# Cross attention's projections in three rounded products, with their parts, first tokens and mask made while the scan ends

## The diff under test

- The tail of `scan_attention` and its last four chunks make the parts of the context and of the keys', queries' and values' weights: ACT rounds 12 pieces of 128x512 (3 after each of the chunks 12 to 15: 8 of the context, 4 of the keys' weights), then 8 more for queries and values after the scan; DVE makes the context's low parts, POOL those of the keys' and the queries' weights; the values' low part is made by POOL at the start of cross attention.
- The first half of x1 (512 tokens) is loaded back during the scan's chunks (`xh`), and its layernorm is done at the scan's end by DVE and POOL. The mask is loaded there too. The last projection tile gets a bank of its own (`grad`).
- Cross attention's 24 products take three fp32r matmuls per 128 rows of K in place of one float32 matmul: 12 matmuls each. The transposed tokens are kept in two parts (ACT high, DVE low).
- The order: PE starts with the transposes of the first half; the products are two keys, the first query (third), six keys, a query, eight values, six queries. The row units begin after the seventh product: two after each of products 7 to 14, 16 and 17, one after each of 18 to 23. The keys of feature tile 1 are loaded after the last product (the place of `ks[1]` holds weights until then), the queries of tile 1 after the last value.
- The identity matrix is kept from the scan.

```
+        def y_bank(k):
+
+            return ps_y[:, :] if k < TILES - 1 else grad[:, 0, :]
...
+        KT, WIDTH = DIM // P, ctx_parts[0].shape[-1]
+        PARTED = [(ahead[0], ctx_parts, t, slice(h * WIDTH // 2, (h + 1) * WIDTH // 2)) for t in range(KT) for h in range(2)]
+        PARTED += [(ahead[1], wk_parts, t, slice(0, DIM)) for t in range(KT)]
+        CONTEXT = 2 * KT
+        PARTS_FROM = NCH - 4
...
+                if k == XT:
+                    sp.wait_ge(o_mm, NQ * 3 * NCH // 4)
+                    for r in range(2):
+                        sp.wait_ge(x1_stored[r], 16 * XT // 2)
+                    sp.dma_start(xh[:, :, :], x1[0:XT * P, :].rearrange("(u p) d -> p u d", p=P)).then_inc(xh_in, 16)
+                    sp.dma_start(mask_s[:, :], mask[0, :].unsqueeze(0).broadcast_to([P, S])).then_inc(mask_in, 16)
...
+            def weights_low(of, parts, first):
+                for t in range(KT):
+                    pool.wait_ge(parts_hi, first + t + 1)
+                hi, lo = parts
+                pool.tensor_tensor(lo[:, :, :], of[:, :, :], hi[:, :, :].bitcast(F32), ALU.subtract).then_inc(parts_set, 1)
+
+            weights_low(ahead[1], wk_parts, CONTEXT)
+            pool.wait_ge(ln_chain, 3)
+            pool.tensor_tensor(rstd[:, :], var_eps[:, :], neghalf[:, :], ALU.pow).then_inc(rstd_set, 1)
+            weights_low(ahead[3], wq_parts, CONTEXT + KT)
...
-            for k in range((NCH - 4) // 2, TILES):
-                residual(k)
+            for i, (of, (hi, lo), t, n) in enumerate(PARTED[:CONTEXT]):
+                dve.wait_ge(parts_hi, i + 1)
+                dve.tensor_tensor(lo[:, t, n], of[:, t, n], hi[:, t, n].bitcast(F32), ALU.subtract).then_inc(parts_set, 1)
+                if i == CONTEXT - 3:
+                    residual(TILES - 2)
+            dve.wait_ge(xh_in, 16)
+            moments_of(dve, 0, lambda u: xh[:, u, :], XT, DIM, stats, moments, mean[:, :], var_eps[:, :], stats_set, ln_chain)
+            residual(TILES - 1)
+            dve.wait_ge(rstd_set, 1)
+            for u in range(XT):
+                i = dve.tensor_scalar(xh[:, u, :], xh[:, u, :], mean[:, u:u + 1], rstd[:, u:u + 1], ALU.subtract, ALU.mult)
+            i.then_inc(xn_set, 1)
+            dve.wait_ge(xn_set, 1)
...
+            def parts_high(pieces):
+                for of, (hi, _), t, n in pieces:
+                    act.wait_ge(ahead_in, 16 * len(ahead))
+                    act.activation(hi[:, t, n], of[:, t, n], ACT.Copy).then_inc(parts_hi, 1)
...
+                if PARTS_FROM <= c < NCH:
+                    parts_high(PARTED[3 * (c - PARTS_FROM):3 * (c - PARTS_FROM + 1)])
+            for of, (hi, _) in ((ahead[3], wq_parts), (ahead[2], wv_parts)):
+                for t in range(KT):
+                    act.activation(hi[:, t, :], of[:, t, :], ACT.Copy).then_inc(parts_hi, 1)
+            act.wait_ge(parts_set, CONTEXT + 2)
...
+                    wait(pe, x1_set, k if k < TILES - 1 else k - 1)
+                    if k == TILES - 1:
+                        pe.wait_ge(w_set, LEARNING)
+                i = pe.matmul(y_bank(k), o_s[:, k % OB, j, :], wo_s[:, j // 2, j % 2, :], start=j == 0, stop=j == NJ - 1)
...
-    PRODUCTS = ([("k", t, h) for t in range(NTILE) for h in range(NG)] + [("q", 0, h) for h in range(NG)]
-                + [("v", i, 0) for i in range(KB)] + [("q", t, h) for t in range(1, NTILE) for h in range(NG)])
-    UNITS_AFTER = (0, 0, 3, 3, 3, 3, 2, 2)
+    PRODUCTS = ([("k", 0, 0), ("k", 0, 1), ("q", 0, 0)] + [("k", t, h) for t in range(1, NTILE) for h in range(NG)]
+                + [("q", 0, 1)] + [("v", i, 0) for i in range(KB)] + [("q", t, h) for t in range(1, NTILE) for h in range(NG)])
+    SECOND_HALF_AT, TURN_AT = 6, 14
+    UNITS_AFTER = {**{i: (0, 2) for i in range(6, 14)}, **{i: (1, 2 if i < 17 else 1) for i in range(15, 23)}}
...
-            sp.dma_start(mask_i[:, :], mask[0, :].unsqueeze(0).broadcast_to([P, S])).then_inc(m_in, 16)
+            sp.dma_start(xin[:, :, :], x1[0, QH:S, :].rearrange("(u p) d -> p u d", p=P)).then_inc(x_in, 16)
             sp.dma_start(bk_s[:, :], bk).then_inc(consts_in, 16)
-            for g in range(NG):
-                sp.dma_start(xin[:, g, :, :], x1[0, g * QH:(g + 1) * QH, :].rearrange("(u p) d -> p u d", p=P)
-                             ).then_inc(x_in[g], 16)
             for of, from_ in ((bq_s, bq), (bv_s, bv.unsqueeze(0).broadcast_to([P, DIM]))):
                 sp.dma_start(of[:, :], from_).then_inc(others_in, 16)
+            stores(range(2))
+            load_keys(0, first_in)
+            stores(range(2, 3))
+            load_queries(0, 0, first_in)
             sp.wait_ge(rows_set, 1)
-            for i in range(QSLOTS):
-                constant_query_rows(i)
-                constant_key_rows(i)
-            stores(range(6))
-            load_keys(0, first_in)
-            stores(range(6, 9))
-            load_queries(0, 0, first_in)
-            stores(range(9, 10))
+            constant_query_rows(0)
+            constant_key_rows(0)
+            stores(range(3, 10))
             load_queries(0, 1, second_in)
-            load_keys(1, k_in[1])
-            stores(range(10, 11))
             maximum_rows(0)
-            stores(range(11, 12))
+            stores(range(10, 12))
+            sp.wait_ge(out_mm, 10 + KB)
             for half in range(NG):
                 load_queries(1, half, q_in[1])
-            stores(range(12, len(JOBS)))
+            stores(range(12, len(JOBS) - 1))
+            sp.wait_ge(out_mm, len(PRODUCTS))
+            load_keys(1, k_in[1])
+            constant_key_rows(1)
+            constant_query_rows(1)
+            stores(range(len(JOBS) - 1, len(JOBS)))
...
-            pool.memset(ident[:, :], 0.0).then_inc(consts_set, 1)
             pool.memset(neghalf[:, :], -0.5).then_inc(consts_set, 1)
             pool.memset(ones[:, :], 1.0).then_inc(consts_set, 1)
-            pool.wait_ge(consts_set, 3)
-            pool.affine_select(out=ident[:, :], in_=ident[:, :], compare_op=ALU.not_equal, fill=1.0,
-                               base=0, pattern=[[-1, P]], channel_multiplier=1).then_inc(consts_set, 1)
-            low_parts(range(1))
+            pool.tensor_tensor(wv_lo[:, :, :], wv_s[:, :, :], wv_hi[:, :, :].bitcast(F32), ALU.subtract).then_inc(wv_set, 1)
+            pool.wait_ge(consts_set, 2)
+            low_parts(range(3))
             norm_scale(0)
-            low_parts(range(1, 3))
-            norm_scale(1)
...
+            def transposed_lo(tiles):
+                for u in tiles:
+                    dve.wait_ge(xt_hi_set, u + 1)
+                    dve.tensor_tensor(xnt_in_lo[:, u, :, :], max_bank[u % 4].rearrange("p (t n) -> p t n", t=KT),
+                                      xnt_in_hi[:, :, u * P:(u + 1) * P].bitcast(F32), ALU.subtract).then_inc(xt_set, 1)
...
+            units = [0, 0]
+            for i, (kind, t, h) in enumerate(PRODUCTS):
+                if kind == "k":
+                    keys(i)
+                if kind == "v":
+                    if t == 0:
+                        dve.wait_ge(others_in, 32)
+                    values(i)
+                if i == 1:
+                    dve.wait_ge(x_in, 16)
+                    moments_set(0, lambda u: xin[:, u, :])
+                if i == 3:
+                    normalised()
+                if i == SECOND_HALF_AT - 1:
+                    transposed_lo(range(TT, TILES))
+                if i == TURN_AT:
+                    maxima_by_rows(0)
+                if i in UNITS_AFTER:
+                    g, count = UNITS_AFTER[i]
+                    for _ in range(count):
+                        maximum(g, units[g])
+                        units[g] += 1
+            assert units == [UNITS, LEAD]
...
+            for i, (kind, _, _) in enumerate(PRODUCTS):
+                if kind == "q":
+                    if i == 2:
+                        act.wait_ge(others_in, 32)
+                    queries((i,))
+                if kind == "k":
+                    j = JOBS.index(PRODUCTS[i])
+                    high_parts(range(j, j + 1))
+                if i == SECOND_HALF_AT - 1:
+                    transposed(range(TT, NG * TT))
...
+                    if kind == "v":
+                        pe.wait_ge(wv_set, 1)
                     at, n = slice(t * P, (t + 1) * P), slice(h * QH, (h + 1) * QH)
+                    xnt_parts = lambda b, k: (xnt_in_lo[:, h * TT:(h + 1) * TT, k, :] if b else
+                                              xnt_in_hi[:, k, n].rearrange("p (u n) -> p u n", n=P))
                     for k in range(KT):
-                        left, right = ((wk_s[:, k, at], ctx_s[:, k, n]) if kind == "k" else
-                                       (ctx_s[:, k, at], wv_s[:, k, :]) if kind == "v" else
-                                       (wq_s[:, k, at], xnt[:, k, n]))
-                        last = pe.matmul(bank[i % 4][:, :], left, right, start=k == 0, stop=k == KT - 1)
```

(39 more changed lines are left out.)

133 lines of the change are left out of this document (60 added, 73 removed).

## The computation

```
x = x + scan_attention(layernorm(x))         # 16 chunks of 64 tokens, states updated chunk by chunk
x = x + cross_attention(layernorm(x), ctx)   # 16 heads of 32
x = x + ffn(layernorm(x))                    # weights mixed from 9 terms by a gate
# cross attention
q = xn @ Wq.T + bq;  k = ctx @ Wk.T + bk;  v = ctx @ Wv.T + bv
p = softmax(where(mask == 0, -1e9, q k^T / sqrt(32)));  y = (p v) @ Wo.T + bo
```

## The kernel as it stood

| | |
|---|---|
| median of 4 runs | 983.66 us (980.25 to 997.51) |
| the profiled execution | 979.36 us; its longest span 977.4 us (core 2) |
| other cores | 932.5 and 935.2 us (cores 4 and 5), 973.1 to 977.3 us (the other five) |
| busy in the span | PE 880.9 us (90%), DVE 601.9 (62%), ACT 327.9, POOL 310.7 |

### One profiled run, no edit

How to read it: one execution, slowest core, us unless ns; L and a number is a source line. 1 busy time by engine, 2 the same in 40 slices (tenths; PEclk the granted TensorE clock), 3 DMA queues, 4 the chain that set the end, 5 groups by cost and what they waited for, 6 DMA issues and landing times. The chain is left out here.

```text
span 977.4 us, 15731 instructions; the slowest of 8 cores (932.5 to 977.4 us)
## 1 busy us (share of the span) xinstructions
PE 880.9 (90%) x6228; PEld 541.9 (55%) x6228; DVE 601.9 (62%) x1012; ACT 327.9 (34%) x600; POOL 310.7 (32%) x194
## 2 busy tenths in 40 slices
PE   5899997788888879989999999999898839999997
PEld 4777886555555534444544444444446726666664
DVE  6434202788888716154356778777557289999851
ACT  3322322334433302201355656666651211221110
POOL 4121212454455313201255766777850000000000
PEclk9999998899999998888778999999999977888887
DMA  8021003700101025750630601303016489999601
GB/s 222 31 65 44 22 1 86 239 3 24 35 25 34 24 78 189 194 97 24 174 67 1 130 2 40 86 2 130 2 36 226 175 283 346 340 344 347 227 1 43
DMA packets 30600, 108.47 MB, mean 111 GB/s; under 512 B 7616, under 2 KB 8000, under 8 KB 28480
## 3 DMA queue, kind: packets, MB, share of 16 engines
q1 hardware_dynamic: 30528, 107.47, 35.4%
HBM read 95.53 MB, written 11.67 MB: 110 GB/s over the span
## 5 line engine op out<-in xcount | busy, mean ns | idle before, releaser
L1149 DVE TENSOR_REDUCE c_neg_max<-c_ps_max 128x1 f32<-128x1024 f32 x128 | 150.3, 1217 | 70.8 <-PE c_ps_max L1465 70.1
L1379 ACT ACTIVATE c_pt<-c_ps_s 128x512 f32<-128x512 f32 x256 | 139.1, 595 | 95.6 <-PE c_ps_s L1440 85.3
L1089 POOL TENSOR_TENSOR c_pt_pair<-c_pt 128x2048 f32<-128x2048 f32 x31 | 148.5, 4798 | 46.0 <-ACT c_pt L1379 46.0
L1440 PE MATMUL c_ps_s<-c_qs,c_ks 100*128 100x512 f32 x256 | 95.9, 450 | 4.2 <-ACT c_pt L1379 3.8
L1671 DVE SCALAR_TENSOR_TENSOR tw<-tw,f_g 128x512 f32<-128x512 f32 x128 | 95.1, 743 | 0.3
L1465 PE MATMUL c_ps_max<-c_ks,c_qs 98*128 98x512 f32 x256 | 80.3, 437 | 8.9 <-DVE c_max_lo L1157 5.5
L1440 PEld LDWEIGHTS c_ps_s<-c_qs,c_ks 100*128 100x128 f32 x256 | 45.3, 196 | 72.9 <-ACT c_pt L1379 55.1
L314 PE MATMUL t_bank<-t_xnt_hi,t_w_hi 128*128 128x512 f32 x192 | 75.2, 392 | 3.6 <-DVE kq L260 2.1
L1748 PE MATMUL f_bank<-xnt_hi,f_w_hi 128*128 128x512 f32 x128 | 63.4, 495 | 15.1 <-DVE f_w_lo L1685 15.1
L314 PE MATMUL t_bank<-t_xnt_hi,t_w_lo 128*128 128x512 f32 x192 | 74.8, 389 | 0.0
L314 PE MATMUL t_bank<-t_xnt_lo,t_w_hi 128*128 128x512 f32 x192 | 74.7, 389 | 0.0
(11 more groups left out here) (221 smaller groups left out, 1482.9 us busy)
## 6 DMA issues: line engine op xcount, KB each, us to landing
tw<-in_tw SPq DMA_DIRECT2D x16, 3456.0 KB, 18.2
t_stage<-in_wqkv SPq DMA_DIRECT2D x12, 512.0 KB, 3.4
c_ks<-k_hi SPq DMA_DIRECT2D x8, 512.0 KB, 9.5
c_qs<-q_hi SPq DMA_DIRECT2D x16, 256.0 KB, 5.9
t_xin<-in_x SPq DMA_DIRECT2D x4, 512.0 KB, 7.1
a_xs<-in_x SPq DMA_DIRECT2D x8, 256.0 KB, 2.7
a_wo_s<-in_wo SPq DMA_DIRECT2D x8, 256.0 KB, 6.2
ahead<-in_ctx_t SPq DMA_DIRECT2D x1, 2048.0 KB, 13.7
```

Of the source, the lines that this page charges most:

```text
L1089: pool.tensor_tensor(pt_pair[:, n % 2, :, :], pt[:, (i - 1) % 4, :, :], pt[:, i % 4, :, :], ALU.add).then_inc(pair_set, 1)
L1149: dve.tensor_reduce(neg_max[:, g % 2, u:u + 1], ps_max[u % 2][:, :, :].rearrange("p t n -> p (t n)"), AX.X, ALU.max, negate=True).then_inc ...
L1379: act.activation(pt[:, i % 4, h, :], ps_s[h % 2][:, :], ACT.Exp, scale=SCALE).then_inc(exp_set, 1)
L1440: pe.matmul(ps_s[h % 2][:, :], ks[t % KSLOTS][0:ROWS, h, kb * P:(kb + 1) * P], qs[t % QSLOTS][0:ROWS, h, half * QH:(half + 1) * QH], start ...
```

## Timing with the edit

Run time went down by 3.3%.

On the chip of the comparison the changed kernel took 967.8 us (median of 7 executions, 945.7 to 1035.3), the kernel before 981.9 (median of 10, 959.9 to 997.5). The ratio is 0.9668, with a 95% interval of 0.9572 to 0.9765: faster by 3.3%. The forecast was 952 us, in a range of 941 to 970. The ratios here leave out executions in which the cores of one half of the chip ran slower than the other's, so that this one keeps two of the seven (945.7 and 950.1 us), while medians hold all of them: by the medians the gain is 1.4%.

What follows compares the result with a forecast made beforehand. PE was taken to bound the product stage, held at clock 0.81. Ending that stage 27.4 us earlier and gaining 4.4 in the score stage gave 983.7 - 31.8 = 952 us, range 941 to 970.

Steps and rivals of the forecast that it cites:

- Products at 2.72 us: Cross attention's product stage: each of 24 products takes 2.72 us at the full clock in place of 4.20, 65.3 us together.
- rival 1: Product stage: products held at clock 0.81 all the same, 3.15 us each, 968 us in all; chance 0.17.
- The handovers: Scan's end: ACT's pieces after chunks 12 to 14 delay each handover by 1.1 to 1.3 us, +3.2 us taken for three.
- The meeting of VectorE and GpSimd: Scan's end: DVE's normalisations wait for POOL's queries' low part, moving the barrier from 358.9 to 365.5 us, +6.6 us.
- PE's start: Start of cross attention: transposes wait for constants 2.1 us after the barrier, start at 367.6 us, take 3.4 at clock 0.50.
- The keys' way through DRAM: After product 7: PE waits about 5 us for stored and reloaded keys and queries, bounds 0 and 9.
- The score stage: Score matmuls after the products: with no 0.81 clock the stage gains 4.4 us.
- the maxima rows: Loads of tile 1's queries and the maxima rows: said to keep 10 us and more in hand.
- The feed-forward: Last stage, from 808 us on: not touched by the change, moves forward whole; a length change above 5 us refutes the prediction.
- Rival 3: Feed-forward: it keeps the full clock too, 928 us in all; chance 0.05.
- the 31.8 of the forecast: Whole kernel: total gain of 31.8 us, 27.4 from the product stage's earlier end and 4.4 from the score stage.

Runs made afterwards that it cites:

- e8: Changed kernel with each product as four float32 matmuls of the rounded high tiles instead of twelve fp32r ones; 957.1 us (953.9 to 982.9).
- f4: e8 repeated on the chip of f1: the changed kernel with float32 products of the rounded high tiles; its time differs from f1's by 7.7 us.
- e4: Changed kernel with GpSimd filling the two constants PE's first transposes wait for ahead of its eight mask-row fills; 955.6 us.
- e6: Changed kernel with ScalarE rounding its three pieces of chunks 12 to 14 ahead of the copy `wout` instead of behind it; 943.8 us in one execution.
- e7: Changed kernel with the second maxima rows sent ahead of tile 2's keys and tile 1's constant rows ahead of its keys; 942.0 us in one execution.
- f1: The changed kernel itself run again beside the kernel before, on another chip; 949.2 us, ratio 1.0036 to the kernel before.
- e1: Changed kernel with the two copies of the constant rows issued ahead of the first stores; 945.5 us.
- e2: Changed kernel with the first queries' stores issued ahead of the loads of the first keys; 966.8 us.
- e3: Changed kernel with the edits of e1 and e2 together; 976.9 us (973.9 to 1040.0).
- f3: f2 plus e4's edit, with GpSimd's queries' low part moved behind the barrier and the values' low part behind the first three jobs; 928.8 us.
- e5: Changed kernel with GpSimd subtracting the queries' low parts ahead of the layernorm's power instead of behind it; 948.5 us, ratio 1.0040 to the kernel before.
- f2: Changed kernel with the edits of e1, e2, e6 and e7 together; 935.5 us.

## Looking back

### Why the prediction was right, and where it was wrong

The direction and the range held. The way there did not: by the forecast's own test (score matmuls from 449 to 466 us, the feed-forward unchanged) it was wrong. They began at 465.9 on core 2, but at 469 to 482 us on the seven others, and the feed-forward of cores 2 and 3 was 23 us shorter. That the ratio of 0.967 meets the forecast's 952/983.7 (0.968) is luck. It comes from executions in which no core is held, the feed-forward included: -16.7 us in the stage, +2.3 in the score stage and -23.1 in the feed-forward on core 2, where the forecast had -27.4, -4.4 and 0.

- **Products at 2.72 us**: right to the digit, and 0.46 us per unit too (two in 0.93 us, 410.60 to 411.53). The stage ran at 1.00 on six cores of eight. That is the outcome of the forecast and not of rival 1 (core 0 and 1 are its case). Its reason, that fp32r matmuls do not bring 0.81 and float32 ones do, got no support: e8 and f4 ran float32 products at the full clock, and e4, like cores 0 and 1 here, was held with fp32r ones.
- **The handovers**: 1.1 us each expected, 0.97 measured; e6 shows their cause.
- **The meeting of VectorE and GpSimd**: normalisations in 6.08 us beside a subtraction of 4.49, the barrier near 365.0 where 365.5 was said. The Trainium skill, "SBUF — State Buffer", section "Who interferes with whom", has that the one who issues first holds the shared port for its whole instruction. Here it agrees: 6.08 us beside the subtraction, which began 0.06 us earlier, and 1.91 without.
- **PE's start**: 367.56 us, 367.6 said, with the transposes at the 0.50 clock (3.33 us to the first product, 3.4 said); e4 takes the 2.4 us away. Core 2 is the earliest, though. Over the eight cores PE starts 8.0 to 11.9 us later than before, 10.8 in the mean, where the forecast had 8.7; why the others lose more was not looked into.
- **The keys' way through DRAM is the step that failed.** 5 us said (5.2 in the sum) with bounds of 0 and 9, 12.6 measured. Two terms were mis-sized. The query's store was taken to land 4.4 us after its issue, the duration of stores with no load ahead of them; behind three key loads it took 10.6. And the constant rows were put "beside" the query loads, though SyncE issues them behind these. After the stall PE ran at 0.50 until 409 us. Two units and a product took 5.7 us there (404.89 to 410.60), 3.65 at the full clock, so this costs 2.1 us more and was not in the sum. In all the stage took 98.3 us, not 87.6; the last 1.2 us of the difference are in small pieces.
- **The score stage is the second step that failed.** -4.4 us said, +2.3 measured. The text said that "the maxima rows keep 10 us and more". They did not: SyncE issues them behind the loads of tile 2, which wait for a store queued behind those of tile 1. e7 gives back 5.4 us in the mean.
- **The feed-forward** was taken as held. On the chip of the comparison it mostly is, in cores 4 to 7 above. Rival 3 (it keeps the full clock, chance 0.05) is what the fastest executions there show: 945.7 and 950.1 us, all cores below 950, though not its 928 us.

The sum of core 2, held in the feed-forward as the forecast had it: -16.7 for the stage, +2.3 for the score stage, so 977.4 - 14.4 = 963.0 us of span. Core 4 after, which is that case, has 963.4. With the 31.8 of the forecast it would have been 945.6.

The deeper error is in what was compared. The forecast took the held core 2 as what stood before and set a full clock against it. Core 4 stood in the same table: its score matmuls began at 466.4, on a core whose scan ends 1.4 us after core 2's. Set against that core, the forecast's own sum came to 455.2 + 1.4 = 456.6, a gain of 9.8 us at equal clock, and the two failed steps (10.7 and 6.7 us) turn it into a loss of 7.6: core 2 after is 7.4 us longer than core 4 before. That is one pair of cores; over all cores of f1's chip the loss is 3.8 us.

**What stays open** is why the product stage is held on fewer cores of the comparison's chip after the change. The kind of matmul, PE's longer idle time ahead of the stage (11.7 us against 4.0) and the stall of 12.6 us in its midst all changed at once. e4, with 9.3 us of idle time, was held on all eight cores, e1 and e2 with 11.7 on none and e3 on two, all on one chip; but these are single executions, and e3's own differ as much. f3, with 5.1 us, f4, with float32 products, and e8 were held nowhere in their profiles, on chips that hardly hold any kernel, so they do not tell the three apart. Nor is it shown that the change keeps cores from being held on every chip. On those two chips 2 of 24 executions of the kernel before had held cores, 5 of 19 of f1 and e5 to e7, 1 of 11 of f2 and f3, and 1 of 9 with float32 products; the counts are small.

### What to carry to other kernels

When cores run at different granted clocks, compare a core at 1.00 with a core at 1.00, and give the clock's share of the forecast a line and a chance of its own; it may be all that there is. Behind a faster engine, follow every DMA of the chain in its queue's order: a small store behind large loads takes their time too, and rows that are ready go first. A subtraction on GpSimd must not only be moved away from one VectorE group, but out of all that something waits for: e5 and f3 each moved one onto the next.

### What the runs showed of the hardware

- TensorE's clock of 0.81 came in pairs of neighbouring cores (0 and 1, 2 and 3, and so on), in one stage and not in the next, and on other pairs in the next execution of the same kernel. The Trainium skill, "TensorE: Matmul & The Clock Gate", section "Seeing it yourself", has a whole die brought to 13/16 of the clock once three of its cores run dense matmuls. The level agrees (0.81). The rest does not: with all eight cores in the first stage the window of 20 to 160 us is at 0.99 or 1.00 on every core (the earlier trace rows show core 2), and from 425 to 450 us cores 2 and 3 are at 1.00 beside cores 0 and 1 at 0.81, all four busy with the same products.
- Chips differ more than the kernels. The same kernel before took 981.9 us as a median in the comparison and 944.4 and 945.6 us on the two chips of e5 to f4.
- A short wait costs more than its length where the granted clock falls behind it: 1.7 to 2.7 us of wait, 3.3 to 6.9 us of time on the six cores of e7 against the changed kernel.
- A 256 KB store took 2.3 us (median of three) and 10.6 when it was issued behind three loads of 0.5 MB.
- VectorE's normalisation of four 128x512 tiles took 7.13 us beside GpSimd's subtraction in f3 and 2.92 in f2, where none had begun ahead of it.
